# Two block loads moved ahead of six-by-two stores in one DMA queue of a fused LoRA and quantized-delta kernel

### What is the reference?

```python
def _L0_cond_ref(x, A, B, adapter_ids):            # SCALING = 1
    Bx = jnp.einsum('bni,bri->bnr', x, B[adapter_ids])
    return jnp.einsum('bnr,bor->bno', Bx, A[adapter_ids]) * SCALING

def _L1_cond_ref(x, weight, bias, scale, wq, wscale, wzp, bq, bscale, bzp):
    W = weight + jnp.einsum('i,ijk->jk', scale * wscale, wq) + jnp.dot(scale, wzp)
    b = bias + jnp.einsum('i,ij->j', scale * bscale, bq) + jnp.dot(scale, bzp)
    return jnp.einsum('bsi,oi->bso', x, W) + b

x = x + _L0_cond_ref(x, L0_cond_A, L0_cond_B, itok_B_4_50)
x = x + _L1_cond_ref(x, L1_cond_weight, L1_cond_bias, condB_scale, wq, condB_wscale, _lenS, bq, condB_bscale, _lenS)
```

### Which lines change?

In the sync queue the wait for the copies of blocks (`kept`) and the loads of blocks 0 and 1, each with its own wait on finished tiles, stand ahead of the twelve stores of G's second half and the waits for them. Blocks 2 and 3 are loaded where they were.

```diff
             sp.dma_start(wq_sb[:].rearrange("p s c -> p (s c)").bitcast(F16)[:, 0:2 * D],
                          a_dram).then_inc(a_back, 16)
+            for slot in range(2):
+                sp.wait_ge(kept[slot], 32 * KEPT_EACH)
+
+            def load_back(j):
+                sp.wait_ge(tile_done, P4_N0 + (j - 1) * COLS + 1)
+                sp.dma_start(xt[:, j % 2].rearrange("p s k c -> p (s k c)"), xt_dram[j]).then_inc(back_in[j % 2], 16)
+                sp.dma_start(t_t[:, j % 2, :], tt_dram[j]).then_inc(back_in[j % 2], 16)
+
+            for j in range(2):
+                load_back(j)
             for c in range(HALF // TILE):
                 store_g(sp, STEPS + c, slice(HALF + c * TILE, HALF + (c + 1) * TILE),
                         half_parts(c), g_out[c])
             for c in range(HALF // TILE):
                 sp.wait_ge(g_out[c], 16 * G_STORES)
-
-            for slot in range(2):
-                sp.wait_ge(kept[slot], 32 * KEPT_EACH)
-            for j in range(PER_BATCH):
-                sp.wait_ge(tile_done, P4_N0 + (j - 1) * COLS + 1)
-                sp.dma_start(xt[:, j % 2].rearrange("p s k c -> p (s k c)"), xt_dram[j]).then_inc(back_in[j % 2], 16)
-                sp.dma_start(t_t[:, j % 2, :], tt_dram[j]).then_inc(back_in[j % 2], 16)
+            for j in range(2, PER_BATCH):
+                load_back(j)
```

### What does the profiler show before the change?

One profiled execution on the slowest core, in us unless ns is written; L12 is line 12 of the kernel. 1 busy time (PEld: TensorE's weight loads), 2 busy tenths in 40 slices (PEclk: granted clock), 3 DMA queues, 4 the chain that ended last, 5 costly groups with the idle time before them and its releaser, 6 DMA issues.

```text
span 1649.7 us, 22735 instructions
## 1 busy us (share of the span) xinstructions
PE 1492.6 (90%) x8946; PEld 845.5 (51%) x8946; DVE 966.1 (59%) x1578; ACT 529.0 (32%) x832; POOL 371.1 (22%) x539
## 2 busy tenths in 40 slices
PE   0347898899999999999999995999999999999996
PEld 0336787777555555555555552444444444444442
DVE  2797676813554646454554637758566566666650
ACT  1464422223435343434435321212222222222220
POOL 2034353542111111111112110112212121222211
PEclk9757999999999999999999997999999999999998
DMA  8887788874676768585676723122222222232210
GB/s 253 285 321 279 274 299 312 285 294 162 220 258 230 253 214 280 193 281 213 227 264 224 257 90 107 58 106 87 97 80 83 91 83 79 87 98 97 93 64 25
DMA packets 91434, 301.12 MB, mean 183 GB/s; under 512 B 19657, under 2 KB 23195, under 8 KB 80192
## 3 DMA queue, kind: packets, MB, share of 16 engines
q1 hardware_dynamic: 60272, 188.00, 34.2%
q10 hardware_dynamic: 14768, 70.13, 11.4%
q0 software_dynamic: 16288, 41.55, 7.1%
HBM read 226.05 MB, written 73.18 MB: 181 GB/s over the span
## 4 chain that ended last, share of the span: by engine, by line
PE 78%; DMA 8%; DVE 5%; ACT 3%; issue 3%; POOL 1%; DVEq 1%; POOLq 0%; SPq 0%; ACTq 0%
PE acc L1389 32%; PE tr L1454 18%; PE acc L1454 13%; PE acc L1373 5%; PE tr L1288 5%; DMA wq_sb<-in_wq 5%; ACT xf L668 2%; PE g_ps L1306 1%; DVE v_nat L980 1%; PE misc L1315 1%; DMA half<-in_lora_a 1%; PE tr L1460 1%; DVE half L980 1%; DMA g_st<-xf 1%; PE acc L1394 1%
## 5 line engine op out<-in xcount | busy, mean ns | idle before, releaser
L1389 PE MATMUL acc<-vt,xt 128*128 128x512 f16 x2304 | 524.2, 379 | 0.0
L1389 PEld LDWEIGHTS acc<-vt,xt 128*128 128x128 f16 x2304 | 222.3, 98 | 233.5
L980 DVE SCALAR_TENSOR_TENSOR v_nat<-wq_sb,coef,v_nat 128x1024 f32<-128x1024 int32 x192 | 239.7, 1282 | 14.7 <-DMA wq_sb<-in_wq 14.4
L531 POOL TENSOR_TENSOR out_sb<-out_sb,v_inv 128x512 f32<-128x512 f32 (+1 forms) x88 | 89.3, 1015 | 646.8 <-ACT out_sb L733 646.7
L960 DVE TENSOR_TENSOR xt<-tr,xt 128x512 f16<-128x512 f32 x104 | 70.9, 689 | 171.4 <-ACT xt L675 171.4
L632 POOL TENSOR_TENSOR xt<-xt,v_inv 128x512 f32<-128x512 f32 x56 | 70.7, 1262 | 396.2 <-ACT xt L903 395.6
L1454 PE MATMUL tr<-vt,wq_sb 128*128 128x512 f16 x672 | 149.6, 379 | 0.8 <-issue 0.8
L1454 PE MATMUL acc<-half,wq_sb 128*128 128x512 f16 x672 | 149.6, 379 | 0.0
L1373 PE MATMUL acc<-vt,half 128*128 128x256 f16 x1152 | 132.8, 277 | 1.3 <-ACT out_sb L733 1.3
L1373 PEld LDWEIGHTS acc<-vt,half 128*128 128x128 f16 x1152 | 113.8, 99 | 17.3 <-ACT out_sb L733 2.3
L733 ACT ACTIVATE out_sb<-acc,x_sc 128x512 f32<-128x512 f32 (+1 forms) x80 | 47.9, 599 | 206.6 <-PE acc L1394 124.0
(11 more groups left out here) (193 smaller groups left out, 1825.4 us busy)
## 6 DMA issues: line engine op xcount, KB each, us to landing
wq_sb<-in_wq SPq DMA_DIRECT2D x256, 512.0 KB, 5.9
x_nat<-in_x ACTq DMA_DIRECT2D x29, 1024.0 KB, 6.6
xt_parts<-xt ACTq DMA_DIRECT2D x26, 1024.0 KB
wq_sb<-xt_parts SPq DMA_DIRECT2D x42, 512.0 KB, 4.2
out<-out_sb POOLq DMA_DIRECT2D x56, 256.0 KB, 3.2
out<-xt POOLq DMA_DIRECT2D x56, 256.0 KB, 3.1
v_nat<-in_weight SPq DMA_DIRECT2D x12, 1024.0 KB, 6.0
v_nat<-xt_parts SPq DMA_DIRECT2D x14, 512.0 KB, 4.0
```

What stands on the lines that cost most here:

```text
L531: pool.tensor_tensor(own, own, v_inv[:, cols], ALU.mult).then_inc(out_ready, 1)
L980: dve.scalar_tensor_tensor(dst, wq_sb[:, n % WQ_SLOTS, :], coef[:, 0, a:a + 1], dst, ALU.mult, ALU.add).then_inc(wq_used, 1)
L1389: pe.matmul(bank[:], xt[:, slot, px, k, :], vt[half][:, pv, k, col:col + TILE], start=(k == 0 and s == 0), stop=False)
```

### How long did it take before?

| what | value |
|---|---|
| median of 3 runs | 1650.21 us (1646.96 to 1651.51) |
| profiled execution, its own time | 1651.43 us |
| its span | 1649.7 us |
| TensorE matmul busy | 1492.6 us, 90% of the span |
| VectorE busy | 966.1 us, 59% |
| DMA, mean | 183 GB/s |
| granted TensorE clock, 1000 to 1010 us | 1.00 |
| granted TensorE clock, 1010 to 1020 us and 1020 to 1030 us | 0.57 and 0.58 |
| granted TensorE clock, 1030 to 1045 us | 1.00 |

### What was expected?

TensorE was taken to bound the kernel on both sides of the seam. Removing 16.4 us of idle time and 1.5 us of slow clock gave 1650.2 - 17.9 = 1632.3 us, range 1628.5 to 1636.5 us.

### Did it help?

Run time went down by 1.3%.

The changed kernel takes 1629.38 us (median of 4 runs, 1627.36 to 1630.4), against 1650.86 us for the kernel before (4 runs, 1646.96 to 1652.46). The ratio is 0.9872, with a 95% interval of 0.9852 to 0.9892. Its profiled execution took 1627.36 us, with a span of 1625.7 us.

The account below looks back on a forecast made before the run.

Parts of the forecast that it names:

- the block's load was late through the stores ahead of it: Sync queue at the seam: block 0's load, behind twelve stores and their landing waits, leaves TensorE idle for 16.38 us.
- the stores would not be held up: Sync queue: both moved loads in by about 993 us, ahead of the first store at 1000.95 us, so no store delay.
- the stacks which close batch 0's tiles would come in time: Batch 0's second tile: `g_st` rows land near 1024.5 us, before the closing product at about 1030.4 us; no new wait.
- The 4.1 us: Load of the second piece's `g_st` rows, started at 1020.35 us: about 4.1 us to land.
- The way to the other side: Seam: waits moved up or large loads hold stores 20 us or more; second tile waits, near 1653 us; slower given 0.01.
- TensorE's clock would stay up: Batch 0's first tile: without idle time its 48 matmuls avoid the granted clock of 0.58, giving 1.5 us more.
- nearly all of the gain would reach the end: After the seam: all later work follows TensorE, so nearly all 17.9 us reach the end.
- The sum: Gain at the seam: 16.4 us of idle time plus 1.5 us from the clock, 17.9 us in all.
- TensorE stand still only at the seam: Whole kernel: TensorE bounds both sides of the seam and is idle only there, for 16.38 us.

### Why was the prediction right, and what its sum left out?

The main cause is the order of one DMA queue. Before the change, the load of block 0 stood behind twelve stores whose second half VectorE made ready late, so it was issued at 1020.13 us although its own waits had been over for some 46 us (the changed kernel issues it 3.83 us after the last copy of a stack, which in the kernel before started at 970.5 us), and TensorE stood idle for 16.38 us. The last of VectorE's work for the second half was, in the kernel before:

```profile
1012.93 0.69 DVE L1041 TENSOR_TENSOR wq_sb<-v_nat,wq_sb 128x512 bf16<-128x512 f32 x1
```

So the 16.38 us are made up of 4.59 us from TensorE's end at 1009.03 us to the end of this instruction at 1013.62 us, 3.70 us until the last store had been issued, 2.81 us of waiting for the stores to land, and 5.28 us from the issue of block 0's load to the first matmul.

With block 0's load alone put ahead of the stores, the stretch from the last main tile's closing product to that of batch 0's first tile (the seam) fell from 50.57 us to 32.53 us and the kernel took 1630.63 us. With block 1's load alone there, the idle time stayed (16.68 us) and the kernel took 1649.03 us, the same as before, with an interval of 0.9988 to 1.0012 for the ratio.

Point by point:

- It was said that the block's load was late through the stores ahead of it and not through its own wait. That held: in the changed kernel it was issued at 968.34 us. Issued from ScalarE's queue with the stores first in the sync queue, it gave the same 32.53 us.
- It was said that the stores would not be held up and that the stacks which close batch 0's tiles would come in time. That held: the stores start 14.24 us after the last main tile's closing product in both kernels and are issued over 16.39 us against 16.37 us, the second piece's rows are asked for 9.4 us before they are needed, and no idle time took the old one's place. The 4.1 us that the prediction gave these rows to land is the median of two unlike loads in the kernel before, 2.4 and 5.7 us; in the changed kernel they took 2.5 us.
- The way to the other side, that the waits or loads moved up hold the stores back, did not come about. By the prediction's own times the second tile would have begun to wait from a hold of 1030.4 - 1024.5 = 5.9 us, not of 20 us.
- It was said that TensorE's clock would stay up, worth 1.5 us. That held: the granted clock is 1.00 from 1000 to 1030 us, where it had been 0.57 and 0.58 in the last 20 us of that stretch, and batch 0's first 48 matmuls take 10.52 us and not 12.04 us, which is 1.52 us. The prediction put the slow tile at a clock of 0.58, which is the mean from 1020 to 1030 us: before, the granted clock was 0.50 from 1025 to 1028 us and 1.00 from 1029 to 1037 us, so the 1.52 us were lost in the first matmuls of that tile.
- It was said that nearly all of the gain would reach the end. That held: from the first tile's closing product to the end the span is 612.42 us before and 612.45 us after.
- The sum was 17.9 us and the seam lost 18.04 us. The medians differ by 1650.86 - 1629.38 = 21.5 us, 3.6 us more than the sum. The prediction had TensorE stand still only at the seam, and its sum took the work ahead of the seam as fixed. Neither is so: in the kernel before, TensorE was busy for 29.0 of the first 100 us and for 153.1 of the next 200 us, and in the six profiled executions the last main tile closed between 980.72 and 986.71 us, at 980.72 us in the changed kernel and at 986.71 us in the one before, the two ends of that spread. It doesn't follow the order of the loads: two experiments that kept the idle time (block 1's load alone moved, both loads right behind the stores) closed it at 983.76 and 982.18 us, two that lost it (block 0's load alone moved, both loads in ScalarE's queue) at 984.92 and 985.19 us. The last two gained 17.8 and 17.0 us on the median of the kernel before that ran beside them, 1648.39 us. So the surplus is put down to the spread ahead of the seam. The profiles show that it arose early: the first of the 48 main tiles closed at 405.92 us in the kernel before and already at 399.44 us in the changed one, while the first load that the change moves is issued at 968.34 us. And against 1648.39 us, the median of 19 runs of the kernel before that were taken beside the experiments and not beside the changed kernel, the difference is 19.0 us, 1.0 us more than the seam lost. What makes the early work vary was not tried. So that the changed kernel came out 2.9 us below the forecast is put down to the early work of these runs; the seam lost only 0.14 us more than the sum.

The Trainium skill, "DMA: Bandwidth & Descriptors", section "Anatomy of one DMA — SWDGE (gpsimd) path", says that DMA engines don't wait on semaphores: the wait is made by the issuing sequencer before dispatch. The section describes DMAs issued from the GpSimd queue, and the loads here are in the sync queue; there the traces agree as far as they can show it. In the kernel before, block 0's load, with nothing left to wait for itself, was issued 2.81 us after the last store had been issued, when the stores had landed; with the wait for their landing put behind the load, it was issued 0.04 us after the last store.

The Trainium skill, "DMA: Bandwidth & Descriptors", section "Issuing engines are not separate DMA queues", says that DMAs started by the scalar, sync and gpsimd engines run on the same 16 engines and interleave. By that rule another queue brings no bandwidth. The seam of 32.53 us with the loads in either queue does not test it, as the first load was issued more than 20 us before TensorE used it in both kernels. But the traces agree elsewhere: the 96 KB load of the second piece's rows, in the GpSimd queue, took 5.7 us from issue to landing in the kernel before, where the two block loads of the sync queue were issued beside it, and 2.5 us in the changed kernel, where none was.

### What carries over to other kernels?

When TensorE waits for a load, look at what stands ahead of it in its DMA queue, not only at its own wait: a load whose data are long ready can be held by stores that wait for a slow producer. Put it ahead of them or into a queue that is free at that time, and check first that its own waits end before the stores are due; only the load that is needed first has to move. Before a difference of medians is explained, cut both traces at the same instructions: here 18.04 us were the change's, and the rest lay in early work, ahead of anything that the change touches.

### What did the runs show of the hardware that was not expected?

- A second block of 1 MB issued behind the first did not make the first land later: 5.28 us from issue to first matmul with it, 5.31 us without.
- The same two loads issued right behind twelve stores of 128 KB, without waiting for these to land, took 6.72 us, so 1.44 us of the 2.77 us won by the earlier issue (0.04 us behind the last store and not 2.81 us) was lost again.
- The first tile after the idle time cost 12.04 to 12.65 us in the three kernels that had it, against 10.52 us without, and the longest did not follow the longest idle time: 12.65 us came after 15.11 us of it (both loads right behind the stores), 12.16 us after 16.68 us (block 1's load alone ahead of them). In the kernels of these last two figures TensorE stood still or nearly so from 1010 to 1020 us, and the granted clock of that stretch was 0.50, the lower of the two levels (1.2 GHz). The extra time of the tile (1.52, 1.64 and 2.13 us) comes to about 7, 8 and 10 matmuls at its start that followed each other in 0.43 us, at a granted clock of 0.50, where the later ones followed in about 0.22 us.
